# Value projections ahead of the sine steps, five sine buffers, and scores in two banks, in a ViT block on 8 cores

### What does this kernel compute?

```python
h = patches @ W_proj.T + b_proj + pos_emb                  # 36 tokens per image, 256 wide
x = layernorm(h)
q, k, v = x @ Wq.T + bq, x @ Wk.T + bk, x @ Wv.T + bv      # 16 heads of 16
sim = q @ k.T / sqrt(16) / (abs(temperature) + 0.1)
scores = sum(alpha[f] * sin(2*pi*sim/freq[f] + phi[f]) for f in range(5))
w = sigmoid(scores); w = w / (w.sum(-1) + 1e-10)
h = h + (layernorm(((w @ v) @ Wo.T) + bo) * gamma + beta)
y = layernorm(h) @ W_exp + b_exp                           # 1024 wide
y = gelu(butterfly(y, up_weights) + up_bias)               # butterfly: 10 stages of 2x2 mixes
y = butterfly(y, down_weights) @ W_con + b_con + down_bias
return h + y
```

### What does the change do?

The four turns and one of scores per head group become two, in two banks, with the small leftover scores beside the first. The value projections (`main_values`, `rest_values`) run between and behind the two `scores`, no longer between sine steps, and what feeds them (`scaled_tokens` on VectorE, `rest_tokens` on GpSimd, the load of `wvo`) is moved ahead. `n` has five buffers, laid over the finished token input `front`. The base transposes and the bias row of the output projection are moved from among the sine steps to the output stage, where two filler products (`keep_clock`) are dropped. `fold_up_low(0)` stands behind the first accumulation, `fold_down` behind the fifth, and the eight up folds use four banks in place of six.

```diff
-NBUF = 3
+NBUF = 5
...
-    front += [("k", 0), ("var",), ("q", 0), ("rb",), ("k", 1), ("q", 1)] + [("s", 0, r) for r in range(5)]
-    front += [("s", 1, r) for r in range(5)]
-    front += [("fold", 0, r, g) for r in range(2) for g in range(DIAG)]
+    front += [("k", 0), ("var",), ("q", 0), ("rb",), ("k", 1), ("q", 1)]
     names = [(name, i % 6) for i, name in enumerate(front)]
-    names += [(("v",), 4)] + [(("fold", 1, g), (5, 0, 1, 2)[g]) for g in range(DIAG)]
-    names += [(("vr",), 3), (("hbT", 0), 1), (("hbT", 1), 2), (("o", 0), 5), (("o", 1), 0)]
-    names += [(("val", hg, vp), (3, 1, 2, 4)[2 * hg + vp]) for hg in range(HG) for vp in range(2)]
-    names += [(("oT", 0), 6), (("oT", 1), 7)] + [(("down", g), (3, 1, 2, 4)[g]) for g in range(DIAG)] + [(("ub",), 6)]
-    names += [(("up", ek, c), (7, 3, 1, 2)[2 * ek + c]) for ek in range(EC) for c in range(2)]
-    names += [(("hT", 0), 4), (("hT", 1), 6)] + [(("lnT", tt), (7, 3, 1)[tt]) for tt in range(NT)]
-    names += [(("m1", m), (2, 4, 6, 7, 3, 1, 2, 4)[m]) for m in range(NB)]
+    names += [(("s", 0, 0), 4), (("s", 0, 1), 5), (("v",), 0), (("s", 1, 0), 1), (("s", 1, 1), 2), (("vr",), 3)]
+    names += [(("fold", 0, r, g), (4, 5, 1, 2)[g]) for r in range(2) for g in range(DIAG)]
+    names += [(("fold", 1, g), (3, 4, 5, 1)[g]) for g in range(DIAG)]
+    names += [(("o", 0), 4), (("o", 1), 5)]
+    names += [(("val", hg, vp), (1, 2, 3, 0)[2 * hg + vp]) for hg in range(HG) for vp in range(2)]
+    names += [(("oT", 0), 6), (("hbT", 0), 1), (("hbT", 1), 2), (("oT", 1), 7)]
+    names += [(("down", g), (1, 2, 3, 0)[g]) for g in range(DIAG)] + [(("ub",), 6)]
+    names += [(("up", ek, c), (7, 1, 2, 3)[2 * ek + c]) for ek in range(EC) for c in range(2)]
+    names += [(("hT", 0), 0), (("hT", 1), 6)] + [(("lnT", tt), (7, 1, 2)[tt]) for tt in range(NT)]
+    names += [(("m1", m), (3, 0, 6, 7, 1, 2, 3, 0)[m]) for m in range(NB)]
...
-        n = sb("n", P, NBUF, COLS)
+        n = front[:, :, :].rearrange("p k c -> p (k c)")[:, 0:NBUF * COLS].rearrange("p (b c) -> p b c", b=NBUF)
...
             load("wqk", w_attn[:, 0:2], t["wqk"])
+            load("wvo", w_attn[:, 2:4], t["wvo"])
             load("up_low", factors["up_low"][:, :], t["up_low"])
             load("down_high", factors["down_high"][:, :], t["down_high"])
             load("w_exp", w_exp[:, :, :], t["w_exp"])
             load("w_con", w_con[:, :, :], t["w_con"])
-            load("wvo", w_attn[:, 2:4], t["wvo"])
...
-                tiles = [open_turn(pe, "s", hg, r) for r in range(4)]
+                tiles = [open_turn(pe, "s", hg, i) for i in range(2)]
...
-                            out = tiles[r][rows, 0:4 * TOK].rearrange("p (a m i) -> p a m i", a=2, m=2)[:, :, im, :]
+                            out = tiles[r // 2][rows, 0:MAIN].rearrange("p (a m i) -> p a m i", a=2, m=4)[:, :, img % 4, :]
...
-                            if rot == 3 and im == 1:
-                                close_turn(ins, "s", hg, r)
+                            if rot == 3 and im == 1 and b == 3:
+                                close_turn(ins, "s", hg, 1)
...
-                bank = open_turn(pe, "s", hg, 4)
                 for img in range(IMGS):
                     rows, quad = rest_place(img)
-                    ins = pe.matmul(bank[rows, quad * TOK:(quad + 1) * TOK],
+                    ins = pe.matmul(tiles[0][rows, MAIN + quad * TOK:MAIN + (quad + 1) * TOK],
                                     k_rest[:, hg, img].rearrange("p h j -> p (h j)"),
                                     qT[:, hg, img * TOK:(img + 1) * TOK],
                                     start=True, stop=True, skip_group_check=True)
-                close_turn(ins, "s", hg, 4)
+                close_turn(ins, "s", hg, 0)
...
-            def main_values(images):
-
-                b = banks[turn["v",][0]]
-                if 0 in images:
-                    open_turn(pe, "v")
-                for img in images:
-                    for k in range(EC):
+            def main_values():
+
+                b = open_turn(pe, "v")
+                for k in range(EC):
+                    pe.wait_ge(xT_ready, k + 1)
+                    for img in range(IMGS):
                         for band in range(4):
                             ins = pe.matmul(b[32 * band:32 * band + 32, img * SLOT:(img + 1) * SLOT],
                                             xnT0[:, k, img * TOK:img * TOK + MAINK],
                                             w_attn[:, 2, k, band * SLOT:(band + 1) * SLOT],
                                             start=(img == 0 and k == 0), stop=(k == EC - 1), skip_group_check=True)
-                if IMGS - 1 in images:
-                    close_turn(ins, "v")
+                close_turn(ins, "v")
 
...
-                for i in range(2):
-                    open_turn(pe, "o", i)
                 for tt in range(NT):
-                    pe.matmul(o_tile(tt), ones_row[:, :], row_bo[:, :], start=(tt != 1), stop=False,
-                              skip_group_check=True)
+                    pe.matmul(o_tile(tt), ones_row[:, :], row_bo[:, :], start=False, stop=False, skip_group_check=True)
 
             def out_proj(hg):
+                if hg == 0:
+                    for i in range(2):
+                        open_turn(pe, "o", i)
                 wait_drained(pe, "oT", hg)
                 for tt in range(NT):
                     ins = pe.matmul(o_tile(tt), oT[:, hg, tt * TT:(tt + 1) * TT], w_attn[:, 3, hg, :],
-                                    start=False, stop=(hg == HG - 1), skip_group_check=True)
+                                    start=(hg == 0 and tt != 1), stop=(hg == HG - 1), skip_group_check=True)
...
             scores(0)
+            pe.wait_ge(loaded["wvo"], 16)
+            main_values()
             scores(1)
+            pe.wait_ge(x_copied, EC)
+            rest_values()
+            pe.wait_ge(alpha_ready, 1)
+            accumulate(0)
             pe.wait_ge(loaded["w_exp"], 16)
             pe.wait_ge(grow_step["up_low"], HALF)
             fold_up_low(0)
-            pe.wait_ge(alpha_ready, 1)
-            accumulate(0)
             accumulate(1)
             fold_up_low(1)
             accumulate(2)
-            pe.wait_ge(loaded["wvo"], 16)
-            pe.wait_ge(xT_ready, EC)
-            main_values(range(0, IMGS // 2))
             accumulate(3)
+            accumulate(4)
             pe.wait_ge(loaded["w_con"], 16)
             pe.wait_ge(grow_step["down_high"], HALF)
             fold_down("down_high", [("fold", 1, g) for g in range(DIAG)])
-            accumulate(4)
-            main_values(range(IMGS // 2, IMGS))
             accumulate(5)
-            pe.wait_ge(x_copied, EC)
-            rest_values()
             accumulate(6)
-            for ek in range(EC):
-                pe.wait_ge(hbE_ready, ek + 1)
-            for i in range(2):
-                turn_base(i)
             accumulate(7)
-            wait_drained(pe, "fold", 1, 0)
+            wait_drained(pe, "fold", 1, 1)
             for c in (8, 9):
-                keep_clock(1, 384, 5)
+                keep_clock(1, 384, 4)
                 accumulate(c)
-            out_bias_row()
             pe.wait_ge(v_main_ready, 1 + 4)
             wait_drained(pe, "v")
             pe.wait_ge(v_rest_ready, 1 + 4)
@@ -693,10 +685,13 @@
                 pe.wait_ge(weights_ready, hg + 1)
                 values(hg)
             turn_out(0)
-            keep_clock(1, 256)
+            for ek in range(EC):
+                pe.wait_ge(hbE_ready, ek + 1)
+            for i in range(2):
+                turn_base(i)
             out_proj(0)
             turn_out(1)
-            keep_clock(1, 256, 6)
+            out_bias_row()
             out_proj(1)
...
             def drain_scores(hg):
-                for r in range(2):
-                    b = wait_filled(act, "s", hg, r)
-                    dst = s[:, hg, 0:2 * MAIN].rearrange("p (a i) -> p a i", a=2)
-                    drain(copy(dst[:, :, 2 * r * TOK:(2 * r + 2) * TOK],
-                               b[:, 0:4 * TOK].rearrange("p (a i) -> p a i", a=2)), "s", hg, r)
-                b = wait_filled(act, "s", hg, 4)
-                drain(copy(s[:, hg, 2 * MAIN:], b[:, 0:QUADS * TOK]), "s", hg, 4)
+                b = wait_filled(act, "s", hg, 0)
+                dst = s[:, hg, 0:2 * MAIN].rearrange("p (a i) -> p a i", a=2)
+                copy(s[:, hg, 2 * MAIN:], b[:, MAIN:MAIN + QUADS * TOK]).then_inc(rest_scored, 1)
+                drain(copy(dst[:, :, 0:4 * TOK], b[:, 0:MAIN].rearrange("p (a i) -> p a i", a=2)), "s", hg, 0)
 
...
             biased_keys(1)
+            masked_queries(1)
             drain_scores(0)
             arguments(0)
-            masked_queries(1)
             arguments(1)
             biased_queries(1)
             for c in range(CHAIN):
@@ -871,16 +863,16 @@
                 if c == 3:
                     drain_up_low(1, 0)
```

(47 more changed lines are left out.)

### What did one profiled run look like?

How to read it: one execution, slowest core, us unless ns; L and a number is a source line. 1 busy time by engine, 2 the same in 40 slices (tenths; PEclk the granted TensorE clock), 3 DMA queues, 4 the chain that set the end, 5 groups by cost and what they waited for, 6 DMA issues and landing times.

```text
span 96.3 us, 2971 instructions; the slowest of 8 cores (91.5 to 96.3 us)
## 1 busy us (share of the span) xinstructions
PE 81.4 (85%) x1084; PEld 62.1 (64%) x1084; DVE 43.2 (45%) x126; ACT 38.6 (40%) x76; POOL 34.4 (36%) x59
## 2 busy tenths in 40 slices
PE   2998899698175999939999999867999979999980
PEld 2983779485073895616554586535999857777750
DVE  4017054536978466409558957349940120000020
ACT  3300006037779778542918901001722794223200
POOL 6910000777599499904349750003030000000000
PEclk9999999999965599996699999999655999999999
DMA  1988999997000029992399707930002000000003
GB/s 25 236 199 289 325 301 311 325 323 256 25 7 3 10 96 100 100 128 26 75 232 242 320 10 176 204 66 7 0 2 2 0 0 0 0 7 0 0 0 123
DMA packets 6419, 10.96 MB, mean 114 GB/s; under 512 B 1701, under 2 KB 4870, under 8 KB 5894
## 3 DMA queue, kind: packets, MB, share of 16 engines
q1 hardware_dynamic: 6406, 10.78, 45.6%
HBM read 8.37 MB, written 2.40 MB: 112 GB/s over the span
## 4 chain that ended last, share of the span: by engine, by line
PE 42%; DMA 30%; issue 7%; SPq 7%; DVE 5%; POOL 5%; ACT 0%; DVEq 0%; POOLq 0%; ACTq 0%
DMA up_scratch<-half_up 8%; PE bank L619 8%; PE bank L628 8%; DMA down_scratch<-half_down 7%; DMA front<-in_front 7%; DMA w_con<-down_scratch 7%; PE bank L605 6%; PE bank L382 3%; PE bank L612 3%; PE bank L440 3%; POOL n L944 2%; PE bank L394 2%; SPq L353 2%; SPq L318 2%; POOL rstd L904 2%
## 5 line engine op out<-in xcount | busy, mean ns | idle before, releaser
L904 POOL TENSOR_TENSOR rstd<-var,half_pow 96x3 f32<-96x3 f32 x3 | 3.3, 1109 | 24.3 <-DVE var L1050 12.2
L484 PE MATMUL bank<-n,alpha_band 32*32 32x288 f32 (+1 forms) x240 | 11.2, 408 | 0.2
L944 POOL TENSOR_SCALAR n<-u 128x648 f32<-128x648 f32 x10 | 8.3, 833 | 7.1 <-remote 2.7
L795 ACT ACTIVATE n<-n 128x648 f32<-128x648 f32 x10 | 7.4, 744 | 8.4 <-DVE n L1083 8.3
L1083 DVE SCALAR_TENSOR_TENSOR n<-n,u 128x648 f32<-128x648 f32 x10 | 8.4, 842 | 4.8 <-POOL n L944 4.8
L484 PEld LDWEIGHTS bank<-n,alpha_band 32*32 32x32 f32 x240 | 7.3, 117 | 4.9 <-issue 3.2
L619 PE MATMUL bank<-xnT,w_up 128*128 128x288 f32 x32 | 8.8, 408 | 0.9 <-DVE xnT L989 0.9
L574 PE MATMUL bank<-zeros 128*128 128x128 f32 (+2 forms) x30 | 7.8, 408 | 1.7 <-POOL zeros L953 1.7
L935 POOL TENSOR_SCALAR u<-s,inv_freq,turns 128x72 f32<-128x72 f32 x10 | 8.5, 850 | 2.0 <-DVE n L1083 1.0
L628 PE MATMUL bank<-gT,w_down 128*128 128x288 f32 x32 | 8.7, 406 | 0.0
L1302 DVE TENSOR_TENSOR u<-bank,hT 128x288 f32<-128x288 f32 x2 | 0.9, 458 | 15.7 <-PE bank L628 15.6
(11 more groups left out here) (124 smaller groups left out, 137.3 us busy)
## 6 DMA issues: line engine op xcount, KB each, us to landing
front<-in_front SPq DMA_DIRECT2D x6, 272.0 KB, 6.2
w_exp<-in_w_exp SPq DMA_DIRECT2D x1, 1028.0 KB, 12.2
up_scratch<-half_up SPq DMA_DIRECT2D x2, 514.0 KB
w_exp<-up_scratch SPq DMA_DIRECT2D x4, 257.0 KB, 5.0
w_con<-in_w_con SPq DMA_DIRECT2D x1, 1024.0 KB, 14.2
down_scratch<-half_down SPq DMA_DIRECT2D x4, 256.0 KB, 6.1
w_con<-down_scratch SPq DMA_DIRECT2D x4, 256.0 KB, 5.2
w_attn<-in_wqk SPq DMA_DIRECT2D x1, 512.0 KB, 8.1
```

What stands on the lines that cost most here:

```text
L484: ins = pe.matmul(held[PART_BANK[x]][32 * to:32 * to + 32, PART_AT[x]:PART_AT[x] + width], alpha_band[rows, (hg * UPARTS + x) * NF + f], n ...
L795: act.activation(n[:, c % NBUF, :], n[:, c % NBUF, :], ACT.Sin, scale=-SIN_SCALE).then_inc(sin_ready, 1)
L904: pool.tensor_tensor(rstd[:, w, :], var[:, w, :], half_pow[:, :], ALU.pow).then_inc(rstd_ready[w], NT)
L944: pool.tensor_scalar(n[:, c % NBUF, :], u[:, c % UBUF, :], 1.0, ROUND, ALU.mult, ALU.add).then_inc(rounded, 1)
```

### What were the times without the change?

| | |
|---|---|
| median of 3 runs | 99.21 us (98.68 to 100.31) |
| the profiled execution, its own time | 97.96 us |
| its span, slowest core (core 3) | 96.3 us |
| spans of the 8 cores | 91.5 to 96.3 us |
| TensorE matmul busy | 81.4 us (85%) |
| VectorE, ScalarE, GpSimd busy | 43.2, 38.6, 34.4 us |
| chain that ended last, by engine | PE 42%, DMA 30%, issue 7% |

### What was predicted before the run?

Two paths meeting at 65 us, output projection (64.48) and transfers (64.88), were taken as the bound behind the sine steps. Earlier store 0.4 and clock 0.3: 99.2 - 0.4 - 0.3 = 98.5 us, range 96.4 to 100.2.

### Did it help?

The kernel now needs 3.0% more time.

The changed kernel takes 101.78 us (median of 6 runs, 101.11 to 104.59), the kernel before 99.63 us beside it. The ratio is 1.0297, 95% interval 1.0238 to 1.0356: 3% slower. The prediction was 98.5 us with a range up to 100.2.

A forecast was written before the change was run, and what follows sets the result against it.

The forecast's parts named there:

- TensorE has less to do between sine steps: Attention path: with five buffers removing TensorE-side waits of GpSimd's rounding (1.41 us at the fourth step), it ends several us earlier.
- a start 0.4 us earlier: Second store of the up half, before at 37.95 us: starts 0.4 us earlier, w_con reads landing near 64.4, not 64.88.
- four shared banks for the up folds: Up folds: the second waits until all four of the first are drained (34.42 us before), limiting the store's gain.
- The attention path should end near 58: Attention path, whose output projection ended at 64.48 us: ends several us earlier, near 58; that alone gives nothing.
- some 6: Ahead of the final folds: TensorE idles some 6 us, waiting for the transfers.
- the transfers decide when the final folds start: Start of the final folds: set by the transfers, ending at 64.88 us before and near 64.4 after.
- An earlier end of attention alone would give nothing: Attention path ending near 58 us: gives nothing alone, since the transfers still end where they did.
- About the same loss: Final folds: TensorE's clock drops in the idle time as before, paid slightly earlier, so roughly 0.3 us come back.

### Why was the prediction wrong?

**The main cause.** The value projections, put ahead of the second scores and of the first up fold, delay what ScalarE, VectorE and the transfers wait for. With them and their drain alone put back among the sine steps (five buffers, two score banks, four fold banks and all else kept) the kernel took 98.14 us, 0.9947 of the kernel before (0.9867 to 1.0027), against 101.78 us, 1.0297 of it. With only the eight leftover products put back it took 99.79 us, 1.0164 of it (1.0009 to 1.0319), so both parts seem to cost, in shares that are rough. The final folds (the products that TensorE runs once `w_con`, the stored down half, is read back) end 3.3 us later by the mean of eight cores (77.8 against 74.5): 2.0 us because they start later, 1.3 because more of them runs at the low clock.

**The wait was not free.** The prediction counted that TensorE has less to do between sine steps, and gave the products ahead no price. Before the change TensorE idled 2.5 us between the first and the second scores, waiting for the masked queries. The main products are 2.2 us of work (0.65 and 1.55 on core 0, at a granted clock of 1.00), which would fit; but TensorE also stops for 0.5 to 2.4 us in the middle of them and for 0.6 to 1.5 us in the second scores, at fixed counts of instructions. With twelve matmul records fewer at the start of the program the first stop moved by exactly twelve records on all eight cores, so it hangs on the place in the program and not on data. What it waits for there is not shown. In the trace of the changed kernel an instruction packet (queue q8, 9 packets and 0.15 MB in the execution) is moved between 24.0 and 24.5 us on core 5 and work goes on at 26.89; on core 0 it is between 23.0 and 23.5, and work goes on at 25.46. The trace does not say for which engine such a packet is. Before the change the second scores ran without a stop: on core 3 such a packet is moved between 23.0 and 23.5, and TensorE was waiting for the masked queries until 26.98 anyhow.

The two stops are 125 matmul records apart, each with its weight load. The two stops together are 1.7 to 3.9 us on a core, 2.8 on average, and the second scores end 1.9 us later; by this estimate they would have ended 0.9 us earlier than before without the stops. No run took the stops away. Behind the scores come the leftover products, 1.95 us at a granted clock of 1.00 (core 0) and 2.90 at a mean of 0.64 (core 5), which hold up the first up fold.

**The step that failed: "a start 0.4 us earlier" for the store of the up half.** The up half is the first part of the folded weights to be drained and stored, and its store was taken for the start of the transfers on which the final folds wait, and it was later. By means over eight cores the second scores end 1.9 us later (31.2 against 29.3), the first up fold starts 3.3 us later, and the up half is drained 2.8 us later (40.6 against 37.8). The second scores are drained in program order inside the first sine steps, so ScalarE sat 3.7 us and VectorE 2.4 us on core 5, the worst one, waiting for them. The prediction's own reason for a small gain only, four shared banks for the up folds, is no cause of the delay: TensorE does wait for a drained bank there, 1.9 us after the change, but with the values back and the banks still shared it waits 1.3 to 1.7 us and the up half is drained at 38.2, against 37.8 before.

**"The attention path should end near 58": wrong too.** The output projection ended at 61.6 on average, 0.8 us earlier than before. Five buffers removed GpSimd's wait for TensorE (0.1 us on average against 2.7), but it waits for late arguments now: in all 6.3 us of idle time ahead of its roundings against 5.3. So TensorE idled 4.7 us ahead of the final folds and not some 6.

**Right: the transfers decide when the final folds start.** They did on all eight cores after the change, and the folds start 2.0 us later on average. An earlier end of attention alone would give nothing; on that point the argument held.

**The clock: the same loss was expected, and it is larger.** "About the same loss" was expected from the idle time ahead of the final folds. TensorE's wait there rose from 1.9 to 4.7 us on average, and the folds behind it from 10.25 to 11.58 us, 1.3 more. The down fold takes 2.37 us on seven cores against 1.48 on the slowest core before (on core 1 at a granted clock of 0.50 throughout), and the bias fold was partly at the low clock already (2.65 us on the slowest core before, where the granted clock was 0.66, and 3.50 on the slowest after, at 0.50; 1.88 at 1.00). The final folds are slow behind a long wait for a transfer, core by core: with four fillers in the gap, the cores left with under 0.6 us idle took 7.0 to 8.7 us for the folds, those with 2.0 to 4.2 us took 10.3 to 11.8. With the values back and the fillers as well, no core waited and all eight took 7.05. The length of the wait does not settle it alone: with only the values back, two cores waited 0.7 and 0.8 us and took 10.3.

**Sum for the slowest cores of the two profiles:** folds 2.53 us later and 1.42 us longer, 3.95 of 4.0 us of span. The later start is the larger share. That this share and the clock can be paid back one by one is not shown: six fillers gave five cores the high clock and left the time at 101.0 to 101.9 us, some 2% above the kernel before, since the three slowest cores had the latest transfers and still idled 3.0 to 3.5 us behind the fillers. And with both value projections back, the folds start no earlier (66.1 against 66.2), since the down half is then drained 3.7 us later (50.8 against 47.1) and its transfers take over as the limit; the time is recovered because the folds last 8.3 us in place of 11.6. The products then fill TensorE until just before the transfers land, with a wait of 0.9 us. Seen so, the change took the work out of a place where it kept the clock up, and put it where others wait for TensorE. What is shown is that the place of the products makes the loss; how it divides between late transfers and the clock is read from the traces, and how much of the late scores is the stops and how much the products' own time was not separated by a run.

### What carries over to other kernels?

Before filling an engine's wait with work, ask whose results stand behind it in that engine's program order, and what the wait hides: here TensorE stopped for 1.7 to 3.9 us on a core inside the work that was moved there and the scores behind it, for a cause that no run shows. Give every moved product a price where it lands, not only a gain where it leaves. And where a late transfer starts the final stage, finishing the other path earlier can cost time: here TensorE's wait ahead of that stage grew from 1.9 to 4.7 us on average, and the stage from 10.2 to 11.6 us, its first fold at a granted clock of 0.50 on core 1. The same work spread up to the transfer's landing kept the clock up (8.3 us), while a fixed amount of filler was too short on the cores with the latest transfers (six products, and still 10.3 to 11.9 us) and, where the gap was small, pushed the stage back (1.3 us) by as much as the clock gave (1.2 us).

### What did the runs show that I had not expected?

- TensorE stopped 0.5 to 2.9 us at the same instruction count on every core, and after the change went on 1.9 to 2.9 us after an instruction packet's transfer in the trace, on all eight cores. The kernel before stops too, 1.60 us on core 3 at 43 us, behind the up folds and off the chain that ended last.
- A delay of 2.8 us at the drain of the up half became 2.0 us at the final folds. A part is the second store: 7.3 us on average after the change against 7.8 before (6.12 on core 5 after, 8.17 on core 3 before, but 8.70 on core 2 after).
- Two kernels whose final folds start at the same time (66.1 and 66.2 us on average) differ by 3.6 us in the median time, and their folds by 3.3 us, by the clock in one stage that takes 7.04 us where the clock stays at 1.00.
